# A graph network on one core: third-stage dense steps dealt to pairs 1 to 10, the last scatter two pairs behind its gather, quads scattered without a bounds check

**Trace summary.** The page is one execution under the profiler, slowest core; times in us unless marked ns, Lnnn a source line. Parts: engine busy times, 40 slices in busy tenths (PEclk is TensorE's granted clock), DMA queues, the critical chain, the costliest instruction groups (busy, mean ns, idle before and its releaser), DMA issues.

```text
span 2892.9 us, 23263 instructions
## 1 busy us (share of the span) xinstructions
PE 975.6 (34%) x5708; PEld 694.8 (24%) x5708; DVE 1707.5 (59%) x3570; ACT 470.3 (16%) x959; POOL 1947.0 (67%) x1964
## 2 busy tenths in 40 slices
PE   0430000011164576777653333333211123333331
PEld 0420000011164444444432222222111012211111
DVE  4100000255566377777778888888788856666663
ACT  0210000000044133323312111111211101111110
POOL 4777777777702777777717775777677436777775
PEclk9975555555577677777765555555555556666665
DMA  5940000010012011111102221222122100000000
GB/s 114 259 158 12 2 2 2 9 15 13 14 17 59 21 40 40 40 40 40 26 14 68 62 62 56 62 61 62 54 44 43 35 13 7 8 7 7 7 7 7
DMA packets 186235, 116.40 MB, mean 40 GB/s; under 512 B 135201, under 2 KB 165746, under 8 KB 186161
## 3 DMA queue, kind: packets, MB, share of 16 engines
q1 hardware_dynamic: 123441, 91.04, 11.0%
q0 software_dynamic: 62720, 24.55, 5.3%
HBM read 71.94 MB, written 48.78 MB: 42 GB/s over the span
## 4 chain that ended last, share of the span: by engine, by line
POOL 35%; DVE 23%; issue 20%; DVEq 8%; PE 7%; ACT 3%; DMA 2%; SPq 1%; POOLq 0%; ACTq 0%; PEld 0%; PEldq 0%
POOL Z L406 18%; DVEq L677 8%; POOL aug L431 6%; POOL P L406 6%; POOL out L461 5%; PE banks L1233 3%; DVE msg L966 2%; DVE turned_ L791 2%; DVE msg L812 1%; PE bank L1208 1%; DVE blk L796 1%; DVE wide L959 1%; DVE carry L803 1%; PE banks L1208 1%; DVE banks L1010 1%
## 5 line engine op out<-in xcount | busy, mean ns | idle before, releaser
L406 POOL DMA_INDIRECT P<-tab_o,i_safe x392 | 381.6, 973 | 150.6 <-issue 122.0
L406 POOL DMA_INDIRECT Z<-tab_b,i_ptr x196 | 201.6, 1028 | 186.9 <-DMA tab_b<-Z 123.0
L406 POOL DMA_INDIRECT Z<-tab_o,i_ptr x196 | 206.9, 1056 | 110.4 <-issue 59.2
L406 POOL DMA_INDIRECT P<-tab_r,i_safe x196 | 191.3, 976 | 124.3 <-DMA tab_r<-Z 63.3
L847 DVE TENSOR_TENSOR sw<-scal,Z 128x14 f32 (+1 forms) x14 | 2.6, 184 | 458.2 <-DMA Z<-aug,i_src 458.2
L461 POOL DMA_INDIRECT out<-P,i_out x196 | 191.5, 977 | 88.8 <-issue 60.2
L406 POOL DMA_INDIRECT Z<-x,i_dst x196 | 186.6, 952 | 94.6 <-issue 63.2
L406 POOL DMA_INDIRECT Z<-aug,i_src x196 | 201.7, 1029 | 63.1 <-issue 61.1
L1194 PE MATMUL banks<-wide 128*32 128x33 f32 x784 | 45.8, 244 | 584.1 <-DVE wide L868 584.1
L406 POOL DMA_INDIRECT Z<-tab_b,i_home x196 | 194.8, 994 | 59.7 <-issue 59.7
L431 POOL DMA_INDIRECT aug<-trow,i_aug x196 | 190.7, 973 | 61.1 <-issue 61.1
(11 more groups left out here) (232 smaller groups left out, 3067.1 us busy)
## 6 DMA issues: line engine op xcount, KB each, us to landing
aug<-wide SPq DMA_DIRECT2D x31, 450.0 KB, 3.6
dx<-x SPq DMA_DIRECT2D x40, 320.0 KB, 3.0
out<-wide SPq DMA_DIRECT2D x40, 320.0 KB, 2.2
wide<-x SPq DMA_DIRECT2D x31, 400.0 KB
wide<-etype SPq DMA_DIRECT2D x13, 896.0 KB, 4.6
tab_o<-P SPq DMA_DIRECT2D x28, 224.0 KB, 2.0
P<-tab_o,i_safe POOLq DMA_INDIRECT x392, 2.3
Z<-x,i_dst POOLq DMA_INDIRECT x196
```

The lines of the kernel that those rows point to most:

```text
L406: nc.gpsimd.indirect_dma_start(to(t), None, table, bass.IndirectOffsetOnAxis(ap=index[:, c, t:t + 1], axis=0), bounds_check=limit, oob_is_ ...
```

**Old kernel.**

| what | value |
|---|---|
| time, median of 3 | 2891.62 us |
| profiled execution, its time and its span | 2894.71 us, 2892.9 us |
| busy: GpSimd (POOL), VectorE (DVE), TensorE (PE), ScalarE (ACT) | 1947.0, 1707.5, 975.6, 470.3 us |
| chain of waits: POOL, DVE, issue, DVEq | 35%, 23%, 20%, 8% |
| quad scatters on POOL | 281.91 us on, 1.28 us apart |
| gathers of O3 on POOL: first starts, last starts | 2037.12, 2288.14 us |
| two-pair loop pass of O3 on DVE | 2125.12 to 2160.88 us |
| gathers of H: first starts, last starts | 2339.97, 2837.74 us |
| idle of POOL before the first and the last pair's scatter | 16.23, 12.39 us (both released by DVE P L930) |
| landing of a gather of O3 or H in the chain of waits | 2.4 us |

**Computes.**

```python
x = _layernorm(x + _L0_gnn_ref(...))   # graph convolution, batch norm over all nodes, relu
x = _layernorm(x + _L1_gnn_ref(...))   # relational messages (16 bases) with attention, summed by dst, relu
x = _layernorm(x + _L2_gnn_ref(x, edge_index, edge_weight))
x = _layernorm(x + _L3_gnn_ref(...))   # tensor product of src rows with edge attributes, summed by dst

def _L2_gnn_ref(y, edge_index, edge_weight):     # three propagation stages
    norm = _gcn_norm(edge_index, edge_weight, num_nodes)
    res = (1.0 - ALPHA) * y
    out = y
    for _ in range(3):
        msg = norm[:, None] * out[row]
        agg = jax.ops.segment_sum(msg, col, num_segments=num_nodes)
        out = jnp.clip(agg * ALPHA + res, 0.0, 1.0)
    return out
```

**Change tried.**

- The three dense steps that stood alone ahead of O3 and the seven woven into every other pair become ten, one woven into each of pairs 1 to 10. There are 40 dense steps as before.
- The bodies of O3 and H are written out for all pairs in place of a hardware loop over the middle ones (TensorE's of H was so already).
- The scatter of H runs two pairs behind the gather, not one; the own parts run three pairs ahead of H, not two, so that those of three pairs stand ahead of O3.
- The quad scatter has no bounds check; the table has spare rows, and the index of an edge that is not the last of its node points at a spare quad of its own.

```diff
-DALONE = {"O1": 2, "O2": 2, "O3": 3}
-DSTEPS = 5 + 2 * PAIRS + ROUNDS
+DALONE = {"O1": 2, "O2": 2, "O3": 0}
+DWOVEN = range(1, 11)
+DSTEPS = DFIRST["O3"] + DALONE["O3"] + len(DWOVEN)
+QUADS = AUG // 4
+SPARE = -(-ROWS * BLOCK // QUADS)
+LAG = 2
...
+        def rounds_of(name, eng, body):
+
+            if name == "O3":
+                for r in range(ROUNDS):
+                    body(r)
+            else:
+                rounds(eng, body)
...
-                return (DFIRST[name] + DALONE[name] + r,) if j == 0 else ()
+                return (DFIRST[name] + DALONE[name] + c - DWOVEN[0],) if c in DWOVEN else ()
...
-                rounds(sp, o_round)
+                rounds_of(name, sp, o_round)
...
-                        bounds_check=N * AUG // 4 - 1, oob_is_err=False).then_inc(gathered["T"][c % RING], 16)
+                        bounds_check=None, oob_is_err=False).then_inc(gathered["T"][c % RING], 16)
             for j in range(RING):
                 pool.wait_ge(gathered["T"][j], GATHER * ROUNDS)
             for c in range(PAIRS):
                 landed("A", c)
-                gather("A", aug, i_src, c, lambda t: Z[:, c, t, 0:AUG])
+                gather("A", aug[0:N], i_src, c, lambda t: Z[:, c, t, 0:AUG])
...
-                if c:
-                    scatter(c - 1)
-            scatter(PAIRS - 1)
+                if c >= LAG:
+                    scatter(c - LAG)
+            for c in range(PAIRS - LAG, PAIRS):
+                scatter(c)
...
-                    for c in range(RING):
+                    for c in range(LAG + 1):
                         own_first(c)
                         own_second(c)
...
-                    if not last(c + RING):
-                        own_first(c + RING)
-                        own_second(c + RING)
+                    if not last(c + LAG + 1):
+                        own_first(c + LAG + 1)
+                        own_second(c + LAG + 1)
                     root("H", c, PT)
                     if not last(c + 1):
                         fetch_h(c + 1)
-            rounds(act, h_round)
+            for r in range(ROUNDS):
+                h_round(r)
...
-            v.tensor_scalar(tb[:, 1], dsts, float(AUG // 4), float(-NOWHERE), ALU.mult, ALU.add)
+            v.scalar_tensor_tensor(tb[:, 1], dsts, float(QUADS), own, ALU.mult, ALU.subtract)
...
-            v.tensor_tensor(tb[:, 1], tb[:, 1], ends, ALU.mult)
+            v.scalar_tensor_tensor(tb[:, 1], tb[:, 1], float(-N * QUADS), ends, ALU.add, ALU.mult)
...
-            v.tensor_scalar(i_aug[:, :, :], tb[:, 1], float(NOWHERE), None, ALU.add).then_inc(roots_in, 1)
...
-                    ahead = () if last(c + RING) else (c + RING,)
+                    ahead = () if last(c + LAG + 1) else (c + LAG + 1,)
...
-    for name, shape, dt in (("aug", (N, AUG), mybir.dt.float32), ("plane", (PLANES, ROWS * BLOCK), mybir.dt.float32),
+    for name, shape, dt in (("aug", (N + SPARE, AUG), mybir.dt.float32), ("plane", (PLANES, ROWS * BLOCK), mybir.dt.float32),
```

More of the change, by code:

```diff
@@ L649, in o_round @@
                             root(name, c, PT)
-                rounds(act, o_round)
+                rounds_of(name, act, o_round)
             def fetch_h(c):
@@ L762, in _ @@
             v.tensor_scalar(i_out[:, :, :], tb[:, 0], float(NOWHERE), None, ALU.add)
-            v.tensor_scalar(i_aug[:, :, :], tb[:, 1], float(NOWHERE), None, ALU.add).then_inc(roots_in, 1)
+            v.scalar_tensor_tensor(i_aug[:, :, :], tb[:, 1], float(N * QUADS), own, ALU.add, ALU.add).then_inc(roots_in, 1)
             dve.wait_ge(roots_out, 1)
@@ L1124, in o_round @@
                         settle()
-                rounds(dve, o_round)
+                rounds_of(name, dve, o_round)
             v.memset(run[:, 0:1], 0.0)
@@ L1155, in h_round @@
                     settle()
-            rounds(dve, h_round)
+            for r in range(ROUNDS):
+                h_round(r)
         @block.tensor
@@ L1306, in o_round @@
                             dense(k)
-                rounds(pe, o_round)
+                rounds_of(name, pe, o_round)
             def turn_h(c, r, j, h):
```

**After the run.** Run time went down by 1.4%.

The changed kernel takes 2851.65 us (median of 4 runs, 2846.80 to 2854.34) against 2891.72 us (4 runs, 2890.44 to 2892.75): 40.1 us less, a ratio of 0.9856 with a 95% interval of 0.9842 to 0.9870 (that of the two medians is 0.9861).

What follows compares the result with a forecast made beforehand. The prediction took VectorE to bound the third propagation stage and GpSimd the quad scatter and the back-to-back last stage. Savings of 28 (waits) + 8 (third stage) + 4 (check) = 40 us gave 2851 us, range 2841 to 2864.

Steps and rivals of the forecast that it cites:

- The waits: Last stage, GpSimd: idle of 16.2 us before the first scatter and 12.4 us before the last pair's vanishes, 28 us.
- The third propagation stage: VectorE is behind the gathers throughout, so its work counts; 8 us less counted.
- the deal with the third own part: Third propagation stage, VectorE: 297.4 us of work before becomes 292.8 us after, 4.6 us less.
- up to 6 from straight code: Third propagation stage: five of seven bodies are loop passes of 35.8 us against 34.5; some 6 us in all.
- The mis-sized term: Third propagation stage, VectorE: a plain pair takes 13.3 us, one with a woven dense step 21.2 us.
- The sum for VectorE after: Third propagation stage, all straight: 27.6 + 10 x 21.2 + 4 x 13.3 = 292.8 us.
- the one for the old deal in straight code: Third propagation stage, VectorE before, with straight code: 37.5 + 18.4 + 7 x 34.5 = 297.4 us.
- The third own part: VectorE, third propagation stage: normalising own rows counted as 18.4 us for two pairs before, 27.6 us after.
- no wait for these two gathers would appear: Third propagation stage: gathers of pairs 0 and 1 have landed before VectorE wants them, so no new wait.
- The check: Quad scatter on GpSimd: 973 ns a piece with check, an unchecked gather 952; 4 us over 196 pieces.
- The feared other side: VectorE and ScalarE wait for instructions in both stages, 2 us a pair, 56 us, ending about 2908 us; slower: chance 0.03.

**Why the prediction was right.**

The forecast was 2851 us; the kernel took 2851.65, from 2891.7. The main cause is the lag of the last stage's scatter, which now runs two pairs of edge chunks behind the gather in place of one: GpSimd sets the last stage, and its only waits on VectorE there, 28.6 us ahead of the first and the last pair's scatters, are gone with the scatter two pairs behind the gather. With one pair of lag put back alone (and with it one own part fewer, the 9.2 us of VectorE work that gets one pair's own rows ready, ahead of the third propagation stage) the kernel took 2877.06 us, 25.4 more, and both waits were back with 16.4 and 12.1 us.

Point by point:

- The waits. The forecast was that one more gather round of 18 us ahead of the first scatter and one more scatter round ahead of the last cover 16.2 and 12.4 us: 28 us. Right, with 3.8 and 8.2 us to spare. The last stage shrank by 32.7 us in the profiled executions. The other 4 us are mostly faster gathers (1056 to 1034 ns, 196 of them), which was not forecast and is not steady: the same gathers took 1052, 1043, 1042 and 1032 ns in the kernels of the four experiments.
- The third propagation stage. The forecast was that VectorE sets it, and 8 us less. VectorE sets it: with only the old deal of the ten dense steps (which compute rows as if no edge reached them; three alone ahead of the stage and seven woven into every other pair, not one in each of pairs 1 to 10) put back, the stage grew by 10.3 us and the kernel by 8.0. The stage shrank by 8.2 us, but this agreement is luck. The forecast had two parts, 4.6 us from the deal with the third own part, and up to 6 from straight code, and counted their 10.6 us as 8 without a row that says why. Straight code alone took 6.5 us off the stage; the deal and the third own part together then took only 1.7 off (296.33 to 294.66).
- The mis-sized term is the plain pair, one without a dense step. It was forecast at 13.3 us and a woven one at 21.2; in straight code with the old deal they took 12.6 and 21.5 us in the mean, so weaving a dense step in costs about 9 us and not 7.9. Three more pairs are woven than before, which makes the 3 us between 4.6 and 1.7. The sum for VectorE after, 292.8 us, came out (293.0) because ten woven pairs took 3.8 us more than forecast and four plain ones 3.6 less; the one for the old deal in straight code, 297.4 us, measured 294.7. The 13.3 us were read from one pair of the kernel before, 0.64 us longer than the same pair in straight code: its small copies took 0.97 and 0.88 us in place of 0.67 and 0.68, which makes 0.50 us of that, and 0.14 us stood ahead of the loop's first instruction.
- The third own part is no free gift of the lag, and it wasn't taken for one (9.2 us in the sum). Beside the new deal it cost only 2.5 us: with two own parts alone VectorE waited 3.5 us each for the gathers of pairs 0 and 1, which the third one fills. Beside the old deal, whose three dense steps alone already give the gathers time, it cost 8.7 us. So the lag and the deal are worth more together than each on its own. That no wait for these two gathers would appear was right.
- The check: forecast 4 us (973 against 952 ns, read from another unchecked indirect DMA), measured 3 us (958 ns). With the check put back at a bound that drops nothing the stage was 3.0 us longer.
- The feared other side, waits for instructions in straight code of 2 us a pair (a size that no row gave), did not show: with the straight code alone the kernel was 10.0 us faster.

The terms 28 + 8 + 4 = 40 stand against 28.6 + 8.2 + 3.0 = 39.8 measured in the stages. The agreement with the median to 1 us is better than the terms deserve: the executions of the changed kernel spread over 7.5 us, and stages that the change doesn't touch moved by up to 3.5 us (5.6 with the check put back).

**What to carry to other kernels.**

Where one engine issues all gathers and scatters and is busy without a gap in the middle of a stage, look at the stage's two ends: a consumer that trails its producer by one round waits there for the latency of the chain (16.2 and 12.4 us here), and one more round of lag covers it if the state it needs ahead (here a third own part) can be made in time that another engine would wait. Work that stands alone ahead of a stage costs its full latency (12.5 us a dense step here), woven into a stage it costs what is left beside the other chain (about 9 us). And read the price of a piece from several of its passes: one plain pair was read at 13.3 us here, and the mean was 12.6.

**What the runs showed of the hardware.**

The five passes of the hardware loop over two pairs took VectorE 177.3 us (35.5 in the mean, the first 35.76), the same ten pairs in straight code 171.2 (34.2 in the mean). In the first pass nine rows of the timeline stood 0.17 to 0.53 us behind "issue", 2.15 us in all; in straight code one did, 0.18 us.

Some gathers of GpSimd take 1.7 us in place of 1.0. Timeline of the kernel before, both engines, start us and us:

```profile
2558.13 1.04 POOL L406 DMA_INDIRECT Z<-tab_o,i_ptr  x1 [0.31 <-issue]
...
2559.29 1.09 DVE L791 TENSOR_TENSOR_SCAN turned_<-cont,turned_ 128x448 f32<-128x448 f32 x1 [0.18 <-issue]
2559.48 1.73 POOL L406 DMA_INDIRECT Z<-tab_o,i_ptr  x1 [0.30 <-issue]
...
2561.52 1.00 POOL L406 DMA_INDIRECT Z<-tab_o,i_ptr  x1 [0.31 <-issue]
```

The gather that began 0.19 us into VectorE's scan took 1.73 us; those at its sides took 1.04 and 1.00. The same shows a pair later (2596.97, 1.78 us; scan from 2596.83). In the changed kernel the engines meet at other moments: 15 of 196 gathers of the last stage took over 1.1 us, before 29, and what they took over 1.0 us sums to 6.1 us, before 10.6. That covers the 22 ns a gather. By the timelines all 29 and all 15 of these slow gathers began within a VectorE instruction with two inputs in SBUF (the scan, the last step of the layer norm `P<-yc,yr` and a few like them), while of those that began within a reduction or a transpose, which have one input (72 before, 66 after), none took over 1.05 us. Begun 0.09 us into the scan a gather took 1.83 us, 0.25 us into it 1.67 and 0.54 us into it 1.38, so each ended about 0.8 us after the scan; one that had begun ahead of the scan took at most 1.05. No run isolated it, but in all six kernels the slow gathers of this stage began within such instructions. The Trainium skill, "SBUF — State Buffer", section "Who interferes with whom", says that a VectorE instruction with two SBUF inputs contends with a GpSimd instruction that reads SBUF; the scan has two, the gather reads its indices there, and the trace agrees for gathers that began within the scan.

The other way round, of VectorE's 22 groups of four small copies (32x2) in stage O3 while GpSimd issued gathers, 13 took 0.82 to 0.88 us and nine 0.66 to 0.68; after the last gather all six took 0.67 or 0.68. Timeline of VectorE after:

```profile
2056.77 0.84 DVE L810 COPY blk<-turned_ 32x2 f32<-32x2 f32 x4
...
2058.02 0.84 DVE L817 COPY carry<-run 32x2 f32<-32x2 f32 x4
```
```profile
2309.68 0.67 DVE L810 COPY blk<-turned_ 32x2 f32<-32x2 f32 x4
...
2311.00 0.68 DVE L817 COPY carry<-run 32x2 f32<-32x2 f32 x4 [0.35 <-issue]
```

A plain pair took 12.63 us beside the gathers and 12.26 after them; of the 0.37 us the copies make 0.33. Which copies are slow was not isolated.
